# Flamingo block with 4-bit weights: places and load times of the feed-forward weight chunks

### What does this kernel compute?

```
h   = concat(context, layernorm(x))                  # B=2: 512 context rows + 256 own rows
q,k,v = layernorm(x) @ Wq.T, h @ Wk.T, h @ Wv.T      # 16 query heads, 4 key heads, head size 96
x   = x + tanh(g_xattn) * softmax(q k^T * 96**-0.5) v @ Wo.T
W   = NF4_CODE[codes] * absmax                       # gate, up, down; blocks of 64, M = 1792
y   = silu(layernorm(x) @ Wg.T) * (layernorm(x) @ Wu.T)
out = x + tanh(g_ffn) * (y @ Wd.T)
```

### Which lines change?

The keys' high and low parts become one tile per batch, and a gap is left behind batch 0's keys and values, so that three places of wf_raw lie over batch 0's keys and values alone, and the fourth over the keys of batch 1. So chunks 0 to 2 are loaded when batch 0's values are done, chunk 3 when the scores of `HALF_KEYS` positions are done, and chunks 4 and 5 at k = 48. xhat shrinks to two rows of tiles, the output rows are put together in wf_raw, and x2 items of batch 0 move from positions 33 and 36 to 39 and 40, with their norm two positions later. Fewer Prelu passes are made in the attention (ATT_STEPS), more in the feed-forward part. The last three chunks (i >= DIRECT) are scaled by GpSimd straight into wf_raw, with no store and no load.

By the formulas, these are the positions of each chunk:

| | DONE_AT, m = 0 to 13 | WF_LOAD | WF_SPLIT |
|---|---|---|---|
| before | -1 2 6 11 16 21 26 30 35 40 45 51 56 60 | 27 27 47 47 48 48 56 57 58 59 60 61 62 64 | 40 43 48 49 50 51 58 59 60 61 62 63 64 66 |
| after | -1 2 8 14 20 26 32 38 44 51 55 59 62 64 | 27 27 27 38 48 48 56 57 58 59 60 | 40 43 46 49 50 51 58 59 60 61 61 62 63 65 |

```diff
+NORM_LATER = (3, 1)
...
-ITEMS += [(33, 1, "x2", 0), (36, 1, "x2", 1), (53, 1, "x2", 2), (53, 2, "x2", 3)]
+ITEMS += [(39, 1, "x2", 0), (40, 1, "x2", 1), (53, 1, "x2", 2), (53, 2, "x2", 3)]
...
-ATT_STEPS = [2, 1, 2] * 16 + [1] * AHEAD + [2] * 7
+ATT_STEPS = [1, 1, 2] * 16 + [1] * 4 + [2] * 8 + [4] + [3] * 4
+
+DIRECT = MT - 3
...
-WF_LOAD = [max(DONE_AT[m] + 4, NCH // B + LAG + 1 if m < 2 else NCH - 1 if m < 4 else NCH if m < AHEAD else
-               NCH + LAST_OF[m - AHEAD] + 2) for m in range(MT)]
-WF_SPLIT = [at + 2 if m >= AHEAD else NCH + m - 2 if m >= 2 else NCH - 8 + 3 * m for m, at in enumerate(WF_LOAD)]
+HALF_KEYS = NCH - NCH // B // 2
+WF_LOAD = [max(DONE_AT[m] + 4, NCH // B + LAG + 1 if m < 3 else HALF_KEYS + 2 if m == 3 else NCH if m < AHEAD else
+               NCH + LAST_OF[m - AHEAD] + 2)
+           for m in range(DIRECT)]
+WF_SPLIT = [at + (1 if at >= NCH + 2 * AHEAD else 2) if m >= AHEAD else NCH + m - 2 if m >= 4 else NCH - 8 + 3 * m
+            for m, at in enumerate(WF_LOAD)]
+WF_SPLIT += [max(DONE_AT[m] + 1, WF_SPLIT[-1] + 1 + m - DIRECT) for m in range(DIRECT, MT)]
...
-        xhat = sb(fixed, "xhat", [P, RT, D], F32)
+        xhat = sb(fixed, "xhat", [P, BR, D], F32)
...
-            kT[b] = [sb(att_kv, f"kT_{s}_{b}", [HD + 1, KV, KEYS], F32R) for s in ("hi", "lo")]
+            kT_parts = sb(att_kv, f"kT_{b}", [HD + 1, KV, 2, KEYS], F32R)
+            kT[b] = [kT_parts[:, :, part, :] for part in range(2)]
             v[b] = sb(att_kv, f"v_{b}", [P, KT, KV, HD + 1], F32)
+            if b == 0:
+                sb(att_kv, "gap", [P, (3 * 2 * FW - KV * (2 * KEYS + KT * (HD + 1)))], F32)
...
         def load_scales(on, i):
-            if i >= 2:
+            if i >= DIRECT + 2:
+                on.wait_ge(w_ready, i - 1)
+            elif i >= 2:
                 on.wait_ge(w_stored[i % 2], 16 * (i // 2))
...
         def load_wf(on, m):
-            if m < 2:
+            if m < 3:
                 on.wait_ge(pv_done, NCH // B)
+            elif m == 3:
+                on.wait_ge(st_done, HALF_KEYS)
             elif m < AHEAD:
-                on.wait_ge(pv_done if m >= 4 else st_done, NCH)
+                on.wait_ge(pv_done if m >= 5 else st_done, NCH)
...
                     if k == DONE_AT[i] + 2:
-                        store_chunk(sp, i)
+                        if i < DIRECT:
+                            store_chunk(sp, i)
...
             def round_wf(m):
-                act.wait_ge(wf_in[m], 16)
+                if m < DIRECT:
+                    act.wait_ge(wf_in[m], 16)
+                else:
+                    act.wait_ge(w_ready, m + 1)
...
                 if u == FIRST + 4:
+                    dve.wait_ge(unit_done, UNIT_AT["x", BR - 1] + 1)
                     normalize(slice(BR, RT), 2)
...
-                    if kind == "wo" and group % KV == KV - 1 and at + 1 == k:
+                    if kind == "wo" and group % KV == KV - 1 and at + NORM_LATER[group // KV] == k:
...
-                    if k == WF_SPLIT[m] + (m < 2):
+                    if k == WF_SPLIT[m] + (m < 3):
                         rest_of_wf(m)
...
-                        pool.tensor_tensor(scale_in[:, i % 2, :], code_in[:, i % HELD, :].bitcast(F32),
-                                           scale_in[:, i % 2, :], ALU.mult).then_inc(w_ready, 1)
+                        to = scale_in[:, i % 2, :]
+                        if i >= DIRECT:
+                            pool.wait_ge(y_done, LAST_OF[i - AHEAD] + 1)
+                            to = wf_raw[:, i % AHEAD, 1, :]
+                        pool.tensor_tensor(to, code_in[:, i % HELD, :].bitcast(F32), scale_in[:, i % 2, :], ALU.mult
+                                           ).then_inc(w_ready, 1)
```

More of the change, by code:

```diff
@@ L309, in cols_of, with out_row @@
             return slice(b[0] * SEQ, (b[-1] + 1) * SEQ)
+        def out_row(r):
+            return wf_raw[:, 2, r // 2, bass.ts(r % 2, D)]
         def up_bank(t):
@@ L434, in _ @@
                     if k == DONE_AT[i] + 2:
-                        store_chunk(sp, i)
+                        if i < DIRECT:
+                            store_chunk(sp, i)
                         if i + HELD < MT:
                             load_codes(sp, i + HELD)
-                    if k == DONE_AT[i] + 4 and i + 2 < MT:
+                    if k == DONE_AT[i] + (4 if i < DIRECT else 2) and i + 2 < MT:
                         load_scales(sp, i + 2)
@@ L445, in _ @@
                         load_wo(sp, n)
-                for m in range(MT):
+                for m in range(DIRECT):
                     if k == WF_LOAD[m]:
@@ L450, in _ @@
                 sp.wait_ge(res_done, r + 1)
-                sp.dma_start(out[bass.ts(r, P), :], xhat[:, r, :]).then_inc(out_done, 16)
+                sp.dma_start(out[bass.ts(r, P), :], out_row(r)).then_inc(out_done, 16)
             sp.wait_ge(out_done, 16 * RT)
@@ L487, in fill @@
                     for c in range(DC):
-                        mm = pe.transpose(o[:, bass.ts(c, P)], xhat[:, i, bass.ts(c, P)], ident[:, :])
+                        mm = pe.transpose(o[:, bass.ts(c, P)], xhat[:, i % BR, bass.ts(c, P)], ident[:, :])
                 elif kind == "q":
@@ L754, in normalize @@
                 for r in range(RT)[sl]:
-                    dve.tensor_scalar(xhat[:, r, :], xres[:, r, :], meanvar[:, r, 0:1], rstd[:, r:r + 1],
+                    dve.tensor_scalar(xhat[:, r % BR, :], xres[:, r, :], meanvar[:, r, 0:1], rstd[:, r:r + 1],
                                       ALU.subtract, ALU.mult).then_inc(xhat_done, 1)
@@ L822, in finish @@
                 dve.wait_ge(y_done, NS + r)
-                dve.scalar_tensor_tensor(out=xhat[:, r, :], in0=bank[:, down_bank(r), :],
+                dve.scalar_tensor_tensor(out=out_row(r), in0=bank[:, down_bank(r), :],
                                          scalar=gate_tanh[:, 1:2], in1=xres[:, r, :], op0=ALU.mult, op1=ALU.add
@@ L903, in _ @@
                 pool.wait_ge(ones_done, B + b)
-                pool.memset(f32(kT[b][0][HD:HD + 1]), 1.0).then_inc(ones_done, 1)
+                pool.memset(f32(kT[b][0][HD:HD + 1, :, :]), 1.0).then_inc(ones_done, 1)
             def rough_power(n, sl):
```

### Where does the old version spend its time?

The page is one execution under the profiler, slowest core; times in us unless marked ns, Lnnn a source line. Parts: engine busy times, 40 slices in busy tenths (PEclk is TensorE's granted clock), DMA queues, the critical chain, the costliest instruction groups (busy, mean ns, idle before and its releaser), DMA issues.

```text
span 450.3 us, 5361 instructions
## 1 busy us (share of the span) xinstructions
PE 421.6 (94%) x2008; PEld 331.4 (74%) x2008; DVE 240.1 (53%) x393; ACT 284.7 (63%) x279; POOL 173.9 (39%) x118
## 2 busy tenths in 40 slices
PE   5999888989999999999898998899599899999997
PEld 5999687666777776777676775566488798888875
DVE  3987556536463473544577644721469534533334
ACT  4365969299975678858857848987553479422010
POOL 5022033054961853929637606929044030400000
PEclk9999999989999999999999999999899999999999
DMA  8960102765635757368735448454474247340002
GB/s 278 335 182 6 43 25 70 227 194 111 212 105 165 182 182 181 83 192 251 231 96 204 88 140 226 160 157 167 142 219 148 63 167 256 140 135 6 0 1 93
DMA packets 24906, 65.99 MB, mean 147 GB/s; under 512 B 9392, under 2 KB 9648, under 8 KB 24880
## 3 DMA queue, kind: packets, MB, share of 16 engines
q1 hardware_dynamic: 24880, 65.65, 47.6%
HBM read 53.48 MB, written 12.09 MB: 146 GB/s over the span
## 4 chain that ended last, share of the span: by engine, by line
PE 73%; DVE 10%; DMA 8%; ACT 5%; issue 2%; SPq 1%; DVEq 0%
PE bank L458 15%; PE bank L460 14%; PE bank L459 14%; PE bank L570 14%; PE bank L536 4%; PE bank L556 4%; PE bank L552 4%; DMA den<-oS 4%; PE bank L553 4%; ACT code_in L683 3%; DVE negmax L804 2%; DMA qT_hi<-negmax 2%; DMA wq_raw<-in_wq_t 1%; DVE hT_lo L885 1%; DVE wf L773 1%
## 5 line engine op out<-in xcount | busy, mean ns | idle before, releaser
L683 ACT ACTIVATE code_in<-code_in 128x1536 f32<-128x1536 f32 (+1 forms) x112 | 165.8, 1484 | 1.3
L916 POOL TENSOR_TENSOR scale_in<-code_in,scale_in 128x1536 f32<-128x1536 f32 x14 | 50.1, 3576 | 105.0 <-ACT code_in L683 105.0
L570 PE MATMUL bank<-prob,v 128*97 128x512 f32 x192 | 90.2, 593 | 0.0
L804 DVE TENSOR_REDUCE negmax<-bank 128x1 fp32r<-128x768 f32 x64 | 61.1, 955 | 40.3 <-PE bank L536 40.1
L707 ACT ACTIVATE prob<-bank 128x1024 f32<-128x1024 f32 x48 | 48.8, 1016 | 41.9 <-PE bank L556 41.7
L458 PE MATMUL bank<-xT_hi,wf 128*128 128x256 f32 (+1 forms) x160 | 52.6, 329 | 1.5 <-DVE wf L773 0.9
L536 PEld LDWEIGHTS bank<-kT_hi,qT_hi 96*128 96x128 f32 x128 | 36.8, 313 | 23.0 <-DVE negmax L804 13.4
L536 PE MATMUL bank<-kT_hi,qT_hi 96*128 96x512 f32 (+1 forms) x128 | 45.8, 439 | 7.6 <-DVE negmax L804 6.6
L460 PE MATMUL bank<-xT_hi,wf 128*128 128x256 f32 (+1 forms) x160 | 52.2, 326 | 0.0
L459 PE MATMUL bank<-xT_lo,wf 128*128 128x256 f32 (+1 forms) x160 | 52.0, 325 | 0.0
L570 PEld LDWEIGHTS bank<-prob,v 128*97 128x97 f32 x192 | 29.9, 164 | 28.0 <-issue 26.6
(11 more groups left out here) (102 smaller groups left out, 855.1 us busy)
## 6 DMA issues: line engine op xcount, KB each, us to landing
code_in<-in_codes SPq DMA_DIRECT2D x14, 768.0 KB, 6.6
scale_in<-in_absmax SPq DMA_DIRECT2D x28, 384.0 KB, 5.8
ffn_weights<-scale_in SPq DMA_DIRECT2D x14, 768.0 KB, 4.5
wf_raw<-ffn_weights SPq DMA_DIRECT2D x14, 768.0 KB, 4.9
wq_raw<-in_wq_t SPq DMA_DIRECT2D x24, 256.0 KB, 6.0
wo_raw<-in_wo_t SPq DMA_DIRECT2D x7, 768.0 KB, 7.4
rB<-softmax_sums SPq DMA_DIRECT2D x16, 192.0 KB, 3.4
ctx_raw<-in_ctx_t SPq DMA_DIRECT2D x8, 256.0 KB, 7.0
```

Of the source, the lines that this page charges most:

```text
L570: mm = pe.matmul(bank[0:HD + 1, 6, :], v[b][:, t, g, :], prob[:, k % RING, a, :], start=t == 0, stop=t == KT - 1)
L683: act.activation(src.bitcast(F32), src if j == 0 else src.bitcast(F32), ACT.Prelu, bias=bias, scale=scale, alpha=alpha).then_inc(bent, 1)
L804: dve.tensor_reduce(negmax[:, n % 2, t:t + 1], bank[:, 4:6, :].rearrange("p a n -> p (a n)")[:, 0:KEYS], AX.X, ALU.max, negate=True).then_ ...
L916: pool.tensor_tensor(scale_in[:, i % 2, :], code_in[:, i % HELD, :].bitcast(F32), scale_in[:, i % 2, :], ALU.mult).then_inc(w_ready, 1)
```

### What were the times without the change?

| quantity | value |
|---|---|
| time, median of 3 runs | 454.97 us (454.72 to 456.22) |
| profiled execution, its own time | 452.04 us |
| its span | 450.3 us |
| TensorE matmul busy | 421.6 us (94%) |
| TensorE weight load busy | 331.4 us (74%) |
| VectorE busy | 240.1 us (53%) |
| ScalarE busy | 284.7 us (63%) |
| GpSimd busy | 173.9 us (39%) |
| Prelu passes of ScalarE (L683) | 112 of 1484 ns |
| scalings of GpSimd (L916) | 14 of 3576 ns |
| moved to and from device memory | 53.48 MB read, 12.09 MB written |

### What happened to the run time?

Run time went down by 2.5%.

The changed kernel takes 443.62 us (median of 4 runs, 442.59 to 445.59) against 454.85 us (454.41 to 456.22): 11.2 us less, a ratio of 0.9753 with a 95% interval of 0.9714 to 0.9793. The profiled execution took 442.59 us and its span is 440.8 us. It was a little faster than its median, and that of the kernel before (452.04 us) was faster than its median too, by 2.8 us.

The account below looks back on a forecast made before the run. TensorE, busy in 94% of the span, was taken to bound the kernel, so only its gaps could be won. The sum 4.9 + 1.1 + 0.9 - 0.5 = 6.4 us gave 448.5 us, range 445.5 to 452.5.

Parts of the forecast that it names:

- The direction: Whole kernel: faster at chance 0.89, within 0.3% at 0.06, slower at 0.05.
- the first mechanism: Before the first down projection: without two chunk loads ahead, the last softmax sums land sooner and TensorE's 4.9 us gap goes.
- The term for the attention: Attention: one more VectorE split, more transfers, and 16 more ScalarE passes behind it, priced at 0.5 us lost through negmax waits.
- The wait of 4.9 us: First down projection waiting for hT_lo: all 4.9 us go, as the output projection until about 318 us covers the landing.
- the 2 us forecast: Last softmax sums for den: landing falls from 10.15 us to about 2 us once chunks 2 and 3 are issued elsewhere.
- The slow clock: Behind the hT_lo gap: TensorE's mean granted clock of 0.77 no longer falls, worth up to 1.1 us.
- The last chunk's wait: Near 434 us: the 0.9 us wait on wf ends, with the last chunk split a stage earlier.
- The rival way to lose time: Moved scalings delay negmax in four or five blocks, 1.7 us each; ScalarE's passes delay late silu: about 457 us; slower 0.05.
- The 1.6 us wait for xhat: TensorE's 1.6 us wait on xhat may stay, since GpSimd still scales a chunk in that stage.

### Why was the prediction wrong?

**What was forecast.** The forecast was 448.5 us, at best 445.5 us, from a sum of 6.4 us saved; measured were 443.62 us, 11.2 us under the kernel before. The direction and the first mechanism were right. The term for the attention failed.

**The main cause.** In the kernel before, two loads of 768 KB are issued right ahead of the last softmax sums, these land only after 10.15 us, and TensorE idles 4.9 us for the first hidden stage (hT_lo) and then runs at 1.2 GHz. The change loads these chunks in the attention, into places freed by the first batch's keys and values and the second's keys. With these two loads alone put back the changed kernel took 448.7 us, and the wait was back (3.9 us). With the rest of the change in place they carry 5.1 us of the 11.2 us, or 6.2 us by the ratios to the kernel before.

**The wait of 4.9 us, forecast as gone once the two loads no longer leave ahead of the sums.** It is gone, as the sums land after 3.48 us. But the loads are not the whole reason. With them away and the old places of the store and the codes, 2.1 to 2.6 us ahead, the sums took 6.8 us to land in two kernels, not the 2 us forecast, and TensorE still waited 1.1 and 1.2 us. With the loads there and the store and the codes some 8 us ahead they took 7.35 and about 6.3 us, and it waited 3.9 and 2.9 us. Only both together closed the gap, and the fewer passes, which moved the store and the codes one position earlier, were not in that step of the forecast.

**The slow clock, forecast as up to 1.1 us.** Right in kind, too small. I took it from one stretch of 5 us that was mostly idle. In stretches of 2 us the granted clock is 0.50 (1.2 GHz) for the first and 0.72 for the second behind the gap: about 3.2 us at half speed, 1.6 us lost. Gap and clock together, 6.5 us, account for the 6.4 us that the profiled executions differ by between positions 46 and 54, against 6.0 us forecast.

**The last chunk's wait, forecast as 0.9 us won.** The wait went, and the last stage became 1.0 us shorter (8.40 us from silu to silu, 9.42 us before). But from position 54 to the end of the span the changed kernel took 96.2 us, where it took 95.7 us, so this part brought nothing on the whole. From position 63 on a stage takes 8.40 us, where one took 8.26 us, at a granted clock of 1.00 in both and with no wait of TensorE. All five kernels with the new places have the 8.4 us, also with all chunks stored, and the three with the old places have 8.26 us; so it goes with the layout, and why stays open. The end behind the last silu is 0.7 us longer in the three kernels that scale in place, and why is open too.

**The attention, forecast as 0.5 us lost.** This is the step that failed, in its sign. I counted one more split, more transfers and some waits for row maxima, and left out what the schedule takes away. The attention became faster. With the two loads put back, and so with most of the gap back (3.9 us) and nothing won behind position 54, the kernel was still 5.0 us faster than the one before by the ratio (95% interval 3.5 to 6.6 us); 1.0 us of this is the shorter gap. The new schedule makes 64 passes in the 48 positions of the attention where the kernel before makes 80, which are two chunks' codes, scales and stores fewer in the queue in which the small transfers wait. In the profiled executions the changed kernel was 3.6 us ahead at position 46. The three waits for the row maxima's transfers (2.7 us) are gone. With the early loads kept, but the old passes and all chunks stored, the kernel took 456.1 us and such waits were 8.8 us in its profiled execution, 6.1 us more than in the kernel before: with the old passes the early loads cost far more than the 0.5 us that I had put down. With the new passes in the attention and still all stored these waits were 0, though that kernel lost time behind the attention and took 451.5 us, a ratio of 0.9964 to the kernel before. So the parts do not add up one by one. Besides, I gave the second norm of batch 0, which comes two positions later in the change, no price at all. With it and its transposes put back alone the kernel took 446.0 us, 2.4 us more (3.2 us by the ratios), and its longest wait for a row maximum was 3.9 us, not 2.6 us.

**What the attention brings on the whole.** One execution is a weak witness here. The kernel before and the one with the two loads moved behind the sums run the same instructions up to position 46, and reach it at 302.6 and 307.2 us; the changed kernel and the one with the new passes and all chunks stored do so too, at 298.9 and 301.4 us. Over all profiled executions the two with the old passes and loads reach it at 304.9 us (mean), two with new passes and the early norm at 302.0 and 303.9 (mean 302.9), three with new passes and the later norm at 298.9, 301.4 and 301.5 (mean 300.6). That is about 2 us for the passes and 2.3 us for the norm, 4.3 us in all, and with the 6.4 us behind it 10.7 of 11.2 us. Both steps are smaller than the 4.7 us between two executions of equal instructions, and of the two kernels with new passes and the early norm one has the early loads and one not, so this is an estimate. The 2.3 us agree with the 2.4 us timed. That the fewer passes bring the 2 us was not shown by a timed run.

**Why small transfers suffer.** In these traces a transfer of 2 KB lands in 1.9 us when nothing large was sent shortly before, in 6.8 us with a store and a load of codes, 768 KB each, 2.1 to 2.6 us ahead, in 7.10 us when three loads of 768 KB leave 6.3 us ahead of it, in 10.15 us when two such loads leave less than 2 us ahead, behind a store and a load of codes. All go out from SyncE. The Trainium skill, "DMA: Bandwidth & Descriptors", section "Queues, rings and completion order", says that one issuing engine's transfers share one ring on each of the 16 DMA engines and are taken in ring order; the landings here agree.

**The rival way to lose time, ScalarE's passes delaying silu in the last stages.** It did not show in the changed kernel: the stretch from 54 to 67 took 83.99 us against 84.22 us. More passes can do harm elsewhere. With them spread just behind the attention, GpSimd scaled a chunk ahead of the last output, and TensorE waited 3.9 us.

### What carries over to other kernels?

Before a small transfer that an engine waits for, list what the same queue sent in the 10 us ahead of it; a load of 768 KB there cost microseconds here, and moving it ahead needs memory that is free by then. Placing the loads behind the small transfer did not help: the kernel became 1.2% slower. Do not count on such a load alone: the other large transfers in that window have to leave too. Price a new schedule by what leaves the crowded stage as well as by what enters it, and ask for the clock behind a gap in stretches short enough to hold only busy time.

### What did the runs show of the hardware?

**Equal code, different clock.** Around 250 us the changed kernel and the one with all chunks stored run the same instructions, and both wait 2.63 us for a row maximum, until 252.34 and 253.35 us. The stretches around that, first of the changed kernel and then of the other:

```profile
252.00:256.00 4.00, 3.66 (x10) 2.99 (x11) 2.85 (x6) 0.23 (x1) 1.27 (x1) 0.60 0.87 210
256.00:260.00 4.00, 4.00 (x22) 3.04 (x21) 3.07 (x6) 2.17 (x2) 0.00 (x0) 0.97 0.00 0
```

```profile
252.00:256.00 4.00, 2.51 (x8) 1.62 (x9) 3.82 (x7) 0.10 (x1) 1.28 (x1) 0.86 0.93 227
256.00:260.00 4.00, 4.00 (x15) 3.59 (x16) 1.33 (x2) 2.29 (x2) 0.00 (x0) 0.50 0.09 18
260.00:265.00 5.00, 5.00 (x17) 3.19 (x16) 2.98 (x7) 0.00 (x0) 0.00 (x0) 0.83 0.01 0
```

In both the clock falls to 1.2 GHz around this wait. By the means of these stretches it stays there for about 3.4 us in the one and for about 6.8 us in the other, which costs the other some 1.7 us more. Much of the spread of several microseconds between runs of one kernel may come from this; that was not tested.

**VectorE behind GpSimd.** The split of a chunk takes VectorE 1.75 us, but it took 5.08 us where GpSimd had started a scaling 0.16 us before. Here are VectorE's and then GpSimd's timeline of the changed kernel:

```profile
330.01 5.08 DVE L798 TENSOR_TENSOR wf<-wf_raw,wf 128x1536 fp32r<-128x1536 f32 x1
```

```profile
329.85 3.62 POOL L946 TENSOR_TENSOR scale_in<-code_in,scale_in 128x1536 f32<-128x1536 f32 x1 [0.18 <-ACT code_in L708]
```

The excess of 3.33 us is nearly the scaling's 3.62 us. The Trainium skill, "SBUF — State Buffer", section "SBUF: two separate sides", states that VectorE and GpSimd share one pair of ports, and that a VectorE instruction with two SBUF inputs waits until a GpSimd instruction that reads SBUF and holds the pair has ended; these two rows agree. The 1.6 us wait for xhat, which the prediction said may stay, stayed.
